# Biases off the matrix engine, split z, scores spread by transfers, and new step lists in a fused graph network

**Profile.** The page is one execution under the profiler, slowest core; times in us unless marked ns, Lnnn a source line. Parts: engine busy times, 40 slices in busy tenths (PEclk is TensorE's granted clock), DMA queues, the critical chain, the costliest instruction groups (busy, mean ns, idle before and its releaser), DMA issues.

```text
span 1442.5 us, 25636 instructions
## 1 busy us (share of the span) xinstructions
PE 1386.7 (96%) x8824; PEld 1221.0 (85%) x8824; DVE 1128.8 (78%) x3539; ACT 964.9 (67%) x2013; POOL 281.8 (20%) x477
## 2 busy tenths in 40 slices
PE   7899999999999999999999999999999998867987
PEld 6798998999998989899999989898989997754465
DVE  4558787878788887878787878878787878886777
ACT  4556676666767676767666676767676765646778
POOL 0111210212121212121121212121212112200067
PEclk9999999999999999999999999999999999888999
DMA  3000010101010000001010101010000100054424
GB/s 112 16 8 9 8 38 1 45 1 45 1 38 8 30 15 23 23 8 38 1 45 1 45 1 45 1 35 11 30 16 8 38 1 30 1 204 148 161 93 153
DMA packets 29885, 55.41 MB, mean 38 GB/s; under 512 B 3386, under 2 KB 4676, under 8 KB 29636
## 3 DMA queue, kind: packets, MB, share of 16 engines
q1 hardware_dynamic: 29764, 53.84, 10.9%
HBM read 28.66 MB, written 25.17 MB: 37 GB/s over the span
## 4 chain that ended last, share of the span: by engine, by line
PE 87%; DVE 9%; ACT 2%; issue 1%; POOL 1%; DMA 0%; DVEq 0%; SPq 0%; POOLq 0%; ACTq 0%
PE G L781 31%; PE F L671 12%; PE F L682 8%; PE F L856 4%; PE F L772 3%; PE F L742 2%; PE F L640 2%; PE F L659 2%; PE F L765 2%; PE F L702 2%; PE F L709 2%; PE F L692 2%; PE F L686 2%; PE F L759 2%; DVE x L1110 2%; PE F L718 1%
## 5 line engine op out<-in xcount | busy, mean ns | idle before, releaser
L933 ACT ACTIVATE G<-G,gbias 128x512 f32<-128x512 f32 (+2 forms) x448 | 239.9, 535 | 152.0 <-PE G L781 148.6
L781 PE MATMUL G<-XW,wih 128*128 128x256 f32 (+2 forms) x1584 | 300.3, 328 | 4.7 <-DVE XW L1239 2.8
L781 PEld LDWEIGHTS G<-XW,wih 128*128 128x128 f32 x1584 | 240.7, 190 | 31.6 <-DVE XW L1239 7.5
L781 PE MATMUL G<-hs,whh 128*128 128x256 f32 (+2 forms) x1152 | 204.2, 312 | 0.3 <-DVE hs L1244 0.2
L671 PE MATMUL F<-y2T,w 128*128 128x512 f32 x768 | 192.6, 401 | 3.0 <-DVE y2T L1122 3.0
L781 PEld LDWEIGHTS G<-hs,whh 128*128 128x128 f32 x1152 | 172.1, 188 | 9.2 <-DVE hs L1244 0.4
L566 POOL TENSOR_TENSOR XW<-H,XW 128x256 fp32r<-128x256 f32 (+1 forms) x112 | 95.6, 871 | 387.9 <-ACT XW L941 387.9
L671 PEld LDWEIGHTS F<-y2T,w 128*128 128x128 f32 x768 | 142.3, 190 | 32.7 <-DVE wg L1074 2.6
L547 POOL TENSOR_TENSOR lnve<-lnmv,eps 128x4 f32<-128x4 f32 x96 | 19.1, 199 | 616.6 <-DVE lnmv L1104 616.6
L1216 DVE SCALAR_TENSOR_TENSOR gact<-G,gact 128x512 f32<-128x512 f32 (+2 forms) x96 | 47.3, 493 | 103.7 <-ACT gact L933 103.6
L946 ACT ACTIVATE tanhc<-cell 128x512 f32<-128x512 f32 (+2 forms) x176 | 90.0, 511 | 50.8 <-DVE cell L1213 26.7
(11 more groups left out here) (181 smaller groups left out, 2809.0 us busy)
## 6 DMA issues: line engine op xcount, KB each, us to landing
xin<-in_x SPq DMA_DIRECT2D x32, 256.0 KB, 2.6
x_dram<-x SPq DMA_DIRECT2D x32, 256.0 KB, 2.0
hpre_dram<-E SPq DMA_DIRECT2D x32, 256.0 KB, 2.0
X<-hpre_dram SPq DMA_DIRECT2D x8, 1024.0 KB, 9.7
X<-x_dram SPq DMA_DIRECT2D x8, 1024.0 KB, 5.5
out_rows<-fin SPq DMA_DIRECT2D x32, 256.0 KB, 2.0
AGG<-in_l_wihT SPq DMA_DIRECT2D x1, 1024.0 KB, 7.3
AGG<-in_l_whhT SPq DMA_DIRECT2D x1, 768.0 KB, 7.5
```

The source lines that it names most:

```text
L781: i = mm(o, weights[:, a, g * D:(g + 1) * D], data[d], start=first and (a, d) == PASSES[0], stop=last and (a, d) == PASSES[-1], skip_group ...
L933: act.activation(gact[:, 0:width] if g == GATE_G else G[:, g, 0:width], G[:, g, 0:width], ACT.Tanh, bias=gbias[:, p - 1, g:g + 1], scale=1 ...
```

**Starting point.**

| | before |
|---|---|
| median of 3 executions | 1439.38 us (1439.16 to 1442.21) |
| the profiled execution's own time | 1444.35 us |
| its span in the trace | 1442.5 us |
| PE busy | 1386.7 us (96%) |
| DVE busy | 1128.8 us (78%) |
| ACT busy | 964.9 us (67%) |
| POOL busy | 281.8 us (20%) |
| chain that ended last | PE 87%, DVE 9%, ACT 2% |

**Computes.**

```python
# layer 0: three graph convolutions, adjacency squared elementwise
h = relu((adj*adj) @ (x @ W1)); h = relu((adj*adj) @ (h @ W2))
x1 = layernorm(x + (adj*adj) @ (h @ W3))
# layer 1: two convolutions with a bias inside, then four LSTMs over windows of 1 to 4 nodes
h = relu(adj @ (x1 @ Wg0 + bg0))
h = relu(adj @ (h @ Wg1 + bg1))
for p in range(1, 5):
    h[:, p-1::p] = lstm_last(windows(h, p), Wih[p-1], Whh[p-1], bih[p-1], bhh[p-1])
x2 = layernorm(x1 + h)
# layer 2: attention
Wh = x2 @ W; s1 = Wh @ a[:128]; s2 = Wh @ a[128:]
e = leaky_relu(s1[:, :, None] + s2[:, None, :]); e[adj == 0] = -inf
x3 = layernorm(x2 + softmax(e) @ Wh)
# layer 3: convolution with the degree-normalised adjacency, two linear layers,
# each followed by a batch norm over all batches and nodes
...
out = layernorm(x3 + layer3(x3))
```

**Patch.**

- Layer 1, first convolution: the product that added adj @ bg0 goes. VectorE takes the bank's maximum with a tile `floor0`, the negated bias term, which gives relu(y + b) - b; the b that is missing is brought in by the next bias tile. This pass was a relu copy on ScalarE.
- Layer 1, second convolution: the bias product goes; VectorE adds a tile `shift1` to the bank in place before the two reads of it.
- Both tiles are made once at the start by a few small products; the eight small transfers that built the old rows go.
- Layer 0, last convolution: z is kept as high and low fp32r parts, and its product with the squared adjacency is three fp32r products in place of one fp32 product. The low part is one more VectorE pass.
- Attention: the second score is summed on VectorE, as the first one is, over tiles of 128 x 128; a transfer stores its 128 x 4 values to memory and a second one loads them back, broadcast to all partitions. The two products, ScalarE's pass and VectorE's pass that made it before go. In the queue, the transfers of the last body stand ahead of the large loads of the stage behind the bodies.
- The order of the steps: a new `ORDER` for bodies 3 to 14, and lists of their own for the first three bodies (`FIRST`) and the last three (`LAST`), in which steps of neighbouring bodies are mixed. Banks are dealt out in turn along the whole plan.

```diff
-    ("stats2", 0), ("ax", 0), ("gates", 0), ("ax", 1), ("hout", 0), ("tanhc", 0), ("stats2", 1), ("h1", 0),
-    ("gates", 1), ("norm2", 0), ("rest", 0), ("tanhc", 1), ("hout", 1), ("s1", 0), ("h1", 1), ("ah1", 0),
...
+    ("ax", 0), ("gates", 0), ("ax", 1), ("tanhc", 0), ("h1", 0), ("hout", 0), ("gates", 1), ("tanhc", 1), ("h1", 1),
+    ("hout", 1), ("ah1", 0), ("rest", 0), ("rest", 1), ("stats2", 0), ("gates", 2), ("tanhc", 2), ("stats2", 1),
...
+FIRST = [
+    ("ax", 0, 0), ("ax", 1, 0), ("h1", 0, 0), ("h1", 1, 0), ("ah1", 0, 0), ("h2a", 0, 0), ("h2b", 0, 0),
+    ("ah1", 1, 0), ("z", 0, 0), ("h2a", 1, 0), ("h2b", 1, 0), ("oz", 0, 0), ("stats1", 0, 0), ("z", 1, 0),
...
+    ("tanhc", 10, 1), ("ax", 1, 2), ("gah", 1, 1), ("h1", 0, 2), ("backT", 0, 1), ("gates", 0, 2), ("gx", 1, 1),
+    ("hout", 0, 2), ("tanhc", 0, 2), ("stats2", 0, 2), ("h1", 1, 2), ("ah1", 0, 2), ("backT", 1, 1),
...
+LAST = [
...
+    ("stats2", 0, 16), ("gates", 1, 16), ("stat", 0, 15), ("tanhc", 1, 16), ("rest", 0, 16), ("hout", 1, 16),
+    ("rest", 1, 16), ("norm2", 0, 16), ("s1", 0, 16), ("gates", 2, 16), ("stat", 1, 15), ("tanhc", 2, 16),
+    ("hout", 2, 16), ("x2T", 0, 16), ("stats2", 1, 16), ("inputs", 3, 16), ("gates", 3, 16), ("tanhc", 3, 16),
...
+    ("norm3", 1, 16), ("hout", 10, 16), ("agg", 0, 16), ("backT", 0, 16), ("stats2", 0, 17), ("agg", 1, 16),
+    ("backT", 1, 16), ("norm2", 0, 17), ("stats2", 1, 17), ("s1", 0, 17), ("norm2", 1, 17), ("stat", 0, 16),
+    ("s1", 1, 17), ("x2T", 0, 17), ("stat", 1, 16), ("x2T", 1, 17), ("s2", 0, 17), ("lrelu", 0, 17),
...
-         "backT": 1, "x2T": 1, "wh": 1, "s2": 1, "pT": 1, "att": 1, "agg": 1, "stat": 2}
+         "backT": 1, "x2T": 1, "wh": 1, "pT": 1, "att": 1, "agg": 1, "stat": 2}
...
-SCALAR_MOVES = {("h1", 0), ("h1", 1), ("z", 0), ("gax", 0), ("gh", 0), ("x2T", 0),
+SCALAR_MOVES = {("h1", 0), ("h1", 1), ("gax", 0), ("x2T", 0),
...
+PLAN = [(step, h, t) for step, h, t in FIRST]
+PLAN += [(step, h, t) for t in range(FIRST_BODIES, LAST_BODY) for step, h in ORDER if active(step, t)]
+PLAN += [(step, h, t) for step, h, t in LAST]
...
-            sp.wait_ge(setup_dve, SETUP_STEPS)
-            sp.wait_ge(setup_pool, MEMSETS)
-            for k in range(4):
-                sp.dma_start(rs4[k:k + 1, 0, :].bitcast(fp32), rs_hl[:, k // 2, :].bitcast(fp32))\
-                  .then_inc(rows_built, 16)
-                sp.dma_start(bg4[k:k + 1, :, :].bitcast(fp32), bg_hl[:, :, k % 2, :].bitcast(fp32))\
-                  .then_inc(rows_built, 16)
-
-            def body(t):
-                for step, h in ORDER:
-                    if not present(step, t):
-                        continue
-                    if step == "oz" and (not isinstance(t, int) or t + 1 < UNITS):
+            def steps(plan):
+                for step, h, t in plan:
+                    if step == "oz" and t + 1 < UNITS:
...
+                    if step == "s1":
+                        u = t - LAG[step]
+                        spread, stored = u * 16, u * 16 + 16
+                        sp.wait_ge(ready["s2"], u * 2 + h + 1)
+                        if u > 0:
+                            sp.wait_ge(s2_spread[h], spread)
+                        sp.dma_start(s2_dram[h].rearrange("(n b) -> n b", b=BH), s2[:, BH * h:BH * h + BH])\
+                          .then_inc(s2_stored[h], 16)
+                        sp.wait_ge(s2_stored[h], stored)
+                        sp.wait_ge(ready["xl"], min((u + 1) * 2 + h + 1, 2 * UNITS))
+                        sp.dma_start(s2b[:, h].rearrange("p b n -> p (b n)"),
+                                     s2_dram[h:h + 1, :].to_broadcast([128, BH * N])).then_inc(s2_spread[h], 16)
...
-            for t in range(BODIES - 1):
-                body(t)
+            steps([p for p in PLAN if p[2] < BODIES - 1 or p[0] == "s1"])
...
-            body(BODIES - 1)
+            steps([p for p in PLAN if p[2] == BODIES - 1 and p[0] != "s1"])
...
+            def bias_rows():
+
+                pe.wait_ge(setup_dve, SETUP_STEPS - 2)
+                pe.wait_ge(loaded_second, 16 * len(SECOND_LOADS))
+                mm(G[0:1, 0, 2 * D:3 * D], rs_col, AT[:], start=True, stop=True)
+                mm(G[0:1, 0, 3 * D:4 * D], bg0_col, wg1_raw, start=True, stop=True).then_inc(setup_pe, 1)
+
+            def bias_tiles():
+
+                pe.wait_ge(setup_dve, SETUP_STEPS - 1)
+                mm(G[:, 1, D:2 * D], rs, bg[:, 0, :], start=True, stop=True)
+                mm(G[:, 2, D:2 * D], wgb, ars, start=True, stop=False)
+                mm(G[:, 2, D:2 * D], bg[:, 1, :], rs, start=False, stop=True).then_inc(setup_pe, 1)
...
-                    mm(per_batch(fill(step, h, t)), A2T[:], z[:, h], start=True, stop=True)\
-                        .then_inc(full(step, h), 1)
+                    o = per_batch(fill(step, h, t))
+                    for a, d in PASSES:
+                        i = mm(o, A2_parts[:, a, :], gah_parts(h)[d], start=(a == d), stop=(a, d) == PASSES[-1])
+                    i.then_inc(full(step, h, t), 1)
...
-                    if isinstance(t, int) and t == 0:
-                        pe.wait_ge(rows_built, 16 * 4 * 2)
-                    mm(o, rs4[:, 0, :], bg4[:, 0:1, :].to_broadcast([128, BH, D]), start=True, stop=False,
-                       skip_group_check=True)
-                    for b in range(BH):
-                        i = mm(o[:, b, :], yT[:, h, b, :], wg0[:], start=False, stop=(b == BH - 1),
-                               skip_group_check=True)
-                    i.then_inc(full(step, h), 1)
+                    for b in range(BH):
+                        i = mm(o[:, b, :], yT[:, h, b, :], wg0[:], start=True, stop=True)
...
-                    mm(o, bg4[:, 1, :], rs4[:].to_broadcast([128, BH, N]), start=True, stop=False)
-                    if isinstance(t, int) and t == 0:
+                    if t == 0:
                         pe.wait_ge(split_lo, 3)
                     for a, d in PASSES:
-                        i = mm(o, wg1[:, a, :], gah_parts(h)[d], start=False, stop=(a, d) == PASSES[-1])
-                    i.then_inc(full(step, h), 1)
+                        i = mm(o, wg1[:, a, :], gah_parts(h)[d], start=(a == d), stop=(a, d) == PASSES[-1])
...
-                if step == "s2":
-                    o = per_batch(fill(step, h, t, needs="x2T"))
-                    for d in (HI, LO):
-                        i = mm(o, ones_r[:], u_parts(h)[d], start=(d == HI), stop=(d == LO))
-                    i.then_inc(full(step, h), 1)
...
-                if step == "x2T":
-                    act.wait_ge(setup_dve, SETUP_STEPS)
-                    if not isinstance(t, int) or t > LAG[step]:
-                        act.wait_ge(hpre_stored[h], (t - LAG[step]) * 16)
-                    act.activation(u_parts(h)[HI], per_batch(bank_of(step, h)), ACT.Copy, scale=wa2[:])\
-                        .then_inc(ready["u_hi"], 1)
...
+                if step == "z":
+                    if t >= LAG["s2"]:
+                        act.wait_ge(ready["E"], half_number("s2", t, h) + 1)
+                    take(step, h, t, gah_parts(h)[HI], "z_hi")
...
-                    take(step, h, t, xl[:, HI, BH * h:BH * h + BH, :], "xl_hi", ACT.Relu)
+                    act.wait_ge(ready["gx_shifted"], n + 1)
+                    act.activation(xl[:, HI, BH * h:BH * h + BH, :], per_batch(bank_of(step, h, t)), ACT.Relu)\
+                        .then_inc(ready["xl_hi"], 1)
...
+                if step in ("z", "gah", "agg"):
+                    name = {"z": "z", "gah": "gy2T", "agg": "agg"}[step]
+                    hi, lo = agg_parts(h, n) if step == "agg" else gah_parts(h)
                     dve.wait_ge(ready[name + "_hi"], n + 1)
-                    V.tensor_tensor(lo, per_batch(bank_of(step, h)), hi.bitcast(fp32), ALU.subtract)\
+                    V.tensor_tensor(lo, per_batch(bank_of(step, h, t)), hi.bitcast(fp32), ALU.subtract)\
                         .then_inc(ready[name], 1)
+                if step == "gh":
+                    wait_filled(dve, step, h, t)
+                    V.tensor_tensor(h1[:, h, :, 0:D], per_batch(bank_of(step, h, t)),
+                                    floor0[:].to_broadcast([128, BH, D]), ALU.max).then_inc(ready["gh1"], 1)
                 if step == "gx":
+                    o = per_batch(bank_of(step, h, t))
+                    wait_filled(dve, step, h, t)
+                    V.tensor_tensor(o, o, shift1[:].to_broadcast([128, BH, N]), ALU.add)\
+                        .then_inc(ready["gx_shifted"], 1)
...
-                    V.scalar_tensor_tensor(u_parts(h)[LO], per_batch(bank_of(step, h)), wa2[:],
-                                           u_parts(h)[HI].bitcast(fp32), ALU.mult, ALU.subtract)\
-                        .then_inc(ready["u"], 1)
...
                     i.then_inc(ready["s1"], 1)
+                    if t > LAG[step]:
+                        dve.wait_ge(s2_stored[h], (t - LAG[step]) * 16)
```

(84 more changed lines are left out.)

236 lines of the change are left out of this document (129 added, 107 removed), and 6 rows, old and new, of tables (FIRST, LAST, ORDER).

**After the run.** About level: a run takes 0.32% less time than it did.

| | before | after |
|---|---|---|
| median | 1439.80 us (20 executions) | 1436.07 us (20 executions, 1432.86 to 1438.95) |
| ratio | | 0.9968, 95% interval 0.9960 to 0.9976 |
| span of the profiled execution | 1442.5 us | 1435.7 us |

The change makes the kernel 0.32% faster, 3.7 us. The forecast was 1405 us, range 1388 to 1426.

The account below looks back on a forecast made before the run. The prediction took TensorE to set the time where the change acts: 1439.4 - 41 (TensorE work removed) + 12 (waits returning) - 5 (ends, net) = 1405 us, range 1388 to 1426.

Parts of the forecast that it names:

- TensorE bounds the steady bodies, and what leaves its list leaves the time: Steady stretch: TensorE, busy 839.4 of 840 us, sets the time; work removed there saves time unless another engine becomes the limit.
- 41 us of TensorE work go: TensorE: four products fewer in each of 32 halves save 32 us, the split last layer-0 product another 9 us.
- VectorE at 90% gives back 12 us in waits: Steady stretch: added passes take VectorE from 82% to about 90% busy, so some TensorE waits return, costing 12 us.
- VectorE as the limit of every unit: Way to a slower kernel: longer chains make VectorE limit all 16 units, 3 us each, 1450 us; chance of slower 0.07.
- The split of z wins 9 us: Last layer-0 product: one plain fp32 product of 1.02 us becomes three fp32r ones of 0.75 us, saving 9 us.
- The ends win 5 us net: Start and end: step lists of their own fill part of TensorE's idle time, 5 us won net of the score's trip.
- The score's trip costs "a few us" in the last body: Second score's way through memory: several steps of slack in the steady list, exposed in the last body, a few us.
- The lists of their own help: Start and end: separate lists can fill part of TensorE's idle 7.9 us of the first 40 and 11.7 of 1240 to 1290.

**Why the prediction was wrong.**

The main cause of the small gain: the change takes 34 us of work off TensorE, and 27 us of waiting and half clock come back, 15 of them at the two ends of the kernel. Two waits make the ends longer. At the start VectorE sits idle for 4.3 us in front of the new bias tiles; with its wait moved behind the weight splits the span fell from 1435.7 to 1429.0 us. In the last body the second score's store and load, and the feature store queued behind them, lie on the chain; without those two transfers in that body the span was 1428.7 us. By medians these two runs gained 4.5 and 5.0 us. The third share, 12 us, is in the steady units: TensorE now waits for VectorE in front of the split product of z and, where GpSimd's subtraction holds up VectorE's passes, in front of two LSTM products.

- **TensorE bounds the steady bodies, and what leaves its list leaves the time: right.** With the biases back as products the steady unit grew from 76.43 to 77.32 us, 0.89 us for four products of 0.23.
- **41 us of TensorE work go: mis-sized.** It was 33.8 us. The 0.25 us for a product was busy time over count, which takes in waits and block edges; start to start in an unbroken row it is 0.232 us. The plain product of z cost 0.86 us, not 1.02, against 0.70 for its three successors: 0.16 us saved per half, not 0.27. That makes 29.7 + 5.2 = 34.9 us; the last 1.1 us is about what the added setup products cost (an estimate).
- **VectorE at 90% gives back 12 us in waits: the size was right by luck, the reason was not.** The steady stages hold 12.1 us more waiting (7.2 and 4.9). They do not come from VectorE's load as such: with the biases back as products VectorE was busy for 87% of the steady stage in place of 91%, and the waits stayed (10.9 against 11.3 us). They stand at a few products whose input comes late. One part are older VectorE passes that got longer where the new order puts them beside GpSimd's subtraction, ahead of the LSTMs' recurrent products: with that subtraction cut to one batch the kernel took 1427.56 us, and the waits fell by 6.7 us. The other part is z, below. VectorE as the limit of every unit, at 3 us a unit, which was the forecast's other way, did not come: 0.65 us came.
- **The split of z wins 9 us: it wins nothing.** Its three products save 0.16 us of work per half, and in each of the 11 steady units weighed TensorE stands 0.34 us in front of the second half's product until VectorE has made the low part. That is what the two halves save, 0.32 us. With z in one tile again this wait was gone, the unit stayed at 76.44 us, and the kernel took 1433.31 us, no slower than with the split.
- **The ends win 5 us net: this is the step that failed most.** They hold 14.6 us more waiting than before (6.5 at the start, 8.1 at the end). The prediction read the idle time there as room that step lists of their own for the first and the last three bodies could fill, and did not follow the chain through it. At the start it missed that VectorE's copies of the bias tiles stand in front of the splits of the LSTM weights and wait for TensorE to finish 24 products of another step. TensorE then ran out of work, and the granted clock was at 1.2 GHz, its lower level, for 6.8 us. The kernel before also had 6.8 us at this level in the start, so that is no difference between the two; the wait is. Its first LSTM started at 57.6 us, after's at 60.2; with the biases as before, in the new order, at 52.8 us and all at 2.4 GHz; with the wait moved, at 54.5 us.
- **The score's trip costs "a few us" in the last body: the mechanism was right, its size was not followed through.** The store took 2.8 us, and the load could only be issued then. The feature store waited in the same queue until the load was out, and landed 4.8 us later, with six loads of 1 MB issued 0.6 us behind it. The first pass of the scores' second half came at 1281.9 us; without the trip at 1272.2. The Trainium skill, "DMA: Bandwidth & Descriptors", section "Latency and other measured facts", puts the fixed part of a transfer down to the receipt's round trip and lets it grow with the load on memory. The trace agrees as far as it goes: the feature stores have a median of 2.0 us, and this one took 4.8; no run varied the load alone.
- **The lists of their own help, but little.** With the one new list in all bodies the kernel took 1440.37 us, 4 us more than after. The new lists do not fit the old path of the score: with the score by products in them the kernel took 1472.41 us. So the score's part has no price of its own from these runs; only its end has.

Sum of the stages (work is each product's start-to-start time in an unbroken row, the rest of a stage is waiting and half clock): work -33.8, steady waits +12.1, ends +14.6, together -7.1 us, against -6.8 us between the profiled spans. The medians differ by only 3.7 us; the profiled execution of before was 4.6 us above its median, and after's 1.4. Other executions of the kernel before near 1444 us had a mean granted clock of 0.980, those near 1438 us 0.984 to 0.986, and the profiled one 0.982, so some of its excess is probably time at half clock; in which stage is not shown, and the waiting that came back may be about 3 us more than this sum has. The forecast had -41 + 12 - 5 = -34.

What stays open: whether the two steady gains add up, since z in one tile and the cut subtraction were not run together, nor the four edits at once; what the new order wins or loses by itself, since the old order was not run with the new parts; and how much of the half clock at the end (39.3 us against 32.9) is cause and how much effect.

**What to carry to other kernels.**

Price products start to start in an unbroken row, and read "busy 99.9%" as "no gap longer than a record's overlap", not as "no waits". Work taken off a full engine pays in the steady part, but the first and the last bodies are set by one chain: follow every new wait and every new round trip through memory there, and look at what stands behind it in the same in-order queue. When an order changes, compare the durations of passes that did not change, since a pass that got longer points to a neighbour on another engine.

**What the runs showed of the hardware.**

- VectorE's passes over SBUF get longer beside GpSimd's two-input subtraction. Four normalising passes took 2.75 us beside it and 1.11 us alone, and the leaky maximum's mean of 834 ns fell to 685 ns when the subtraction was cut. In all, VectorE was 25 us less busy (1226.5 to 1201.1). The slowed pass is held until the subtraction is over: all 43 normalising passes of over 0.6 us in the kernel after end 0.08 to 0.09 us behind the end of a subtraction. The Trainium skill, "SBUF — State Buffer", section "SBUF: two separate sides", says that GpSimd and a VectorE instruction in a two-port mode or with two inputs in SBUF share one pair of ports; the one that starts first holds it for its whole length and the other blocks. The trace agrees in that: the passes end with the subtraction, and in the 2.57 us of three subtractions VectorE got four passes through that take 1.11 us alone.
- The granted clock fell to 1.2 GHz for 6.8 us in the start after TensorE had idled for 3.9 us. It stayed at 2.4 GHz where that wait was 1.4 us.
